# A chunked state scan moved from channels on partitions to states on partitions, 16 chunks in place of 8

### What does this kernel compute?

```python
x_sub = x[:, ::2]                                   # (1, 2048, 256)
x_sub = x_sub * rsqrt(mean(square(x_sub), -1) + EPS) * g_norm
xz = einsum('bld,ed->ble', x_sub, w_in) + b_in
x_proj, gate = split(xz, 2, axis=-1)
c_sum = Cm.sum(axis=0)                              # (64,)
def step(h, xt):                                    # h: (1, 256, 64)
    h = tanh(h * A + xt[:, :, None] * Bm)
    y = h @ c_sum + Dv * xt
    return (h, y)
h_last, ys = scan(step, h0, swapaxes(x_proj, 0, 1))
out = swapaxes(ys, 0, 1) * silu(gate)
out = einsum('bld,ed->ble', out, w_out) + b_out     # then repeated twice along the rows
```

### What does the change do?

The scan runs 16 chunks of 128 steps, so there are 148 steps in a row. The states lie on the partitions: partition = half of the channels and state (2 x 64), and in the free dimension 128 channels by 16 chunks, 2048 elements per partition, cut into four groups of 512. A is turned once.

- x*B comes from TensorE, straight into PSUM: 8 matmuls of 256 columns for each step in fp32r, whose 128 rows hold x and B in high and low parts. For that x is split in two parts (ScalarE and VectorE), written to DRAM (9.7 MB) in three runs and read back in blocks of four steps, 16 DMAs for each block, into a tile of zeros that holds x spread; two such tiles alternate.
- h*A is formed by GpSimd for channels 0 to 87 and by VectorE for 88 to 127. VectorE adds it to the PSUM banks of x*B in place, and ScalarE takes the tanh of them, 512 elements at a time.
- y is formed in each step by four float32 matmuls of 512 columns, each with a weight matrix 32 wide that writes its own 32 partitions (a column group); they accumulate 16 steps in a bank, which VectorE then transposes in 32x32 blocks and adds to Dv*x.
- In the stage before, the projections of x come first and those of the gate after; the diagonal matrices go. The zeroing of the inbox and the loads of x for `project_out` move into the scan.

```diff
--- before.py
+++ after.py
@@ -21,12 +21,16 @@
 NT = T // P
 NPAIR = TP // P
 CH = 512
-CHUNKS = 8
+CHUNKS = 16
 LEN = TP // CHUNKS
 WARM = 20
-BL = 12
-RING_X = 4
-XW = WARM + TP + LEN - BL + 2 * BL
+XW = WARM + TP + LEN
+BX = 4
+BY = 16
+JR, RR = 16, 8
+X_RUNS = ((0, 8), (8, 32), (32, (WARM + LEN) // BX))
+RUN_ORDER = (0, 2, 1)
+HELD = 32
...
+        def x_parts(i):
+            b0, b1 = X_RUNS[i]
+            return held[:, b0:b1] if b1 <= HELD else late[:, 0:b1 - b0]
+
+        def x_part(i, part, h):
+            return x_parts(i)[:, :, part, h, :].rearrange("p b (t c) -> p b t c", c=CHUNKS)
+
+        def x_steps(i, h):
+            b0, b1 = X_RUNS[i]
+            over = k.xpT[:, h, b0 * BX:b0 * BX + TP].rearrange("p (c l) -> p c l", l=LEN)[:, :, 0:(b1 - b0) * BX]
+            return over.rearrange("p c (b t) -> p b t c", t=BX)
...
+            sp.wait_ge(b_low, DH)
+            sp.dma_start(a["b_rows"], bexp[:, :, :, :, :, :].rearrange("p u q h g s -> p (u q h g s)").bitcast(F32)).then_inc(b_saved, 16)
+            sp.wait_ge(b_saved, 16)
+            for j in range(JR):
+                sp.dma_start(k.Bw[RR * j:RR * j + RR, :, :].bitcast(F32),
+                             a["b_rows"].rearrange("(m j) (r e) -> j r m e", j=JR, r=RR)[j]).then_inc(k.b_in, 16)
+            sp.wait_ge(x_low, DH)
+            for u in range(2):
+                save_x(sp, k, a, 0, u, x_parts(0))
+            sp.wait_ge(cleared, 2)
+            sp.wait_ge(k.rows_saved[0], 32)
+            for blk in range(2):
+                load_x_rows(sp, k, a, blk)
+            for n, i in enumerate(RUN_ORDER[1:]):
+                sp.wait_ge(x_low, DH * (n + 2))
+                for u in range(2):
+                    save_x(sp, k, a, i, u, x_parts(i))
             sp.dma_start(a["x_proj"].rearrange("(h p) t -> p h t", p=P), k.xpT[:, :, WARM:WARM + TP]).then_inc(k.x_saved, 16)
-            sp.wait_ge(ab_in, 64)
+            sp.wait_ge(ab_in, 48)
+            sp.wait_ge(k.rows_saved[len(X_RUNS) - 1], 32)
...
+            dve.wait_ge(meansq, NC)
+            for n, i in enumerate(RUN_ORDER):
+                for h in range(DH):
+                    dve.wait_ge(x_high, DH * n + h + 1)
+                    dve.tensor_tensor(x_part(i, LOW, h).bitcast(F32R), x_steps(i, h), x_part(i, HIGH, h), ALU.subtract).then_inc(x_low, 1)
+            dve.wait_ge(summed, 1)
+            dve.tensor_copy(k.A2[:, :], ps[:, 0, 0:P]).then_inc(copied, 1)
+            dve.tensor_copy(k.csum[:, 0, :], ps[:, 2, 0:NS]).then_inc(copied, 1)
+            dve.tensor_copy(k.csum[:, 1, :], ps[:, 2, 0:NS]).then_inc(copied, 1)
+            dve.wait_ge(y_zero, 1)
+            for h in range(DH):
+                rows = slice(h * NS, (h + 1) * NS)
+                spots = k.Wy[rows, :, :].rearrange("p t m -> p (t m)")[:, h:h + (BY - 1) * (2 * BY + DH) + 1:2 * BY + DH]
+                dve.tensor_copy(spots, ps[rows, 1, 0:1].to_broadcast([NS, BY])).then_inc(copied, 1)
...
+            for i in RUN_ORDER:
+                for h in range(DH):
+                    act.activation(x_part(i, HIGH, h).bitcast(F32R), x_steps(i, h), ACT.Copy).then_inc(x_high, 1)
...
+def save_x(eng, k, a, i, u, parts):
+
+    b0, b1 = X_RUNS[i]
+    rows = 2 * DH * BX * CHUNKS
+    eng.dma_start(a["x_rows"][b0:b1, :, u * rows:(u + 1) * rows].rearrange("b p e -> p b e"),
+                  parts.rearrange("p b q h e -> p b (q h e)")).then_inc(k.rows_saved[i], 16)
+
+
+def load_x_rows(sp, k, a, blk):
+
+    for j in range(JR):
+        sp.dma_start(k.X[RR * j:RR * j + RR, blk % 2, :, j, :].bitcast(F32),
+                     a["x_rows"][blk].rearrange("(m j) (r e) -> j r m e", j=JR, r=RR)[j]).then_inc(k.rows_in[blk % 2], 16)
...
+    STEPS = WARM + LEN
+    NBX = STEPS // BX
+    NBY = LEN // BY
+    G = 4
+    GD = P // G
+    GW = GD * CHUNKS
+    POOL_D = 88
+    RING = 3
...
+        def u(g):
+            return ps[:, 4 + g, :].rearrange("p (d c) -> p d c", c=CHUNKS)
+
+        def state(t, d0, d1):
+            return hist[:, t % RING, d0:d1, :]
+
+        @block.sync
+        def _(sp):
+            loaded = 0
+            for blk in range(2, NBX):
+                for i, (b0, b1) in enumerate(X_RUNS):
+                    if b0 == blk and i:
+                        sp.wait_ge(k.rows_saved[i], 32)
+                sp.wait_ge(xb_ready, G * BX * (blk - 1))
+                load_x_rows(sp, k, a, blk)
+                if blk >= 12 and loaded < NG_LN:
+                    for i in range(1, len(X_RUNS)):
+                        if loaded == 0:
+                            sp.wait_ge(k.rows_saved[i], 32)
+                    rows = slice(loaded * LNG // 2, (loaded + 1) * LNG // 2)
+                    sp.dma_start(k.stream[:, :, :].rearrange("p (i j) c -> p i (j c)", j=2)[:, rows, :],
+                                 a["x"].rearrange("(i p j) c -> p i (j c)", p=P, j=2)[:, rows, :]).then_inc(k.x_in[loaded], 16)
+                    if loaded == 0:
+                        sp.wait_ge(k.zeros_ready, 1)
+                    sp.dma_start(a["inbox"][loaded * 1024:(loaded + 1) * 1024, :].rearrange("(s p) c -> p s c", p=P),
+                                 k.zeros[:, :].unsqueeze(1).to_broadcast([P, 8, D])).then_inc(k.inbox_zeroed, 16)
+                    loaded += 1
...
+        @block.tensor
+        def _(pe):
+            def products(t):
+                blk, tl = t // BX, t % BX
+                if tl == 0:
+                    pe.wait_ge(k.rows_in[blk % 2], 16 * JR * (blk // 2 + 1))
+                for g in range(G):
+                    if t:
+                        pe.wait_ge(h_ready, G * (t - 1) + g + 1)
+                    for m in (2 * g, 2 * g + 1):
+                        half = (m % 2) * JR * CHUNKS
+                        last = pe.matmul(ps[:, 4 + g, half:half + JR * CHUNKS], k.Bw[:, m, :],
+                                         k.X[:, blk % 2, m, :, tl * CHUNKS:(tl + 1) * CHUNKS], start=True, stop=True)
+                    last.then_inc(xb_ready, 1)
+
+            def outputs(t):
+                n = t - WARM
+                by, tl = n // BY, n % BY
+                if tl == 0 and by >= 2:
+                    pe.wait_ge(y_turned, by - 1)
+                pe.wait_ge(h_ready, G * (t + 1))
+                for g in range(G):
+                    last = pe.matmul(ps[GD * g:GD * (g + 1), 1 + by % 2, :], k.Wy[:, tl, :],
+                                     state(t, GD * g, GD * (g + 1)).rearrange("p d c -> p (d c)"), start=(tl == 0), stop=(tl == BY - 1))
+                last.then_inc(y_step, 1)
+
+            pe.wait_ge(k.b_in, 16 * JR)
+            for t in range(STEPS + 1):
+                if t < STEPS:
+                    products(t)
+                if t - 1 >= WARM:
+                    outputs(t - 1)
+            pe.wait_ge(counted, 1)
+            pe.matmul(ps[:, 4, 0:1], k.ones[:, :], count[:, :], start=True, stop=True).then_inc(summed, 1)
+
+        @block.gpsimd
+        def _(pool):
+            for t in range(1, STEPS):
+                for g, (d0, d1) in enumerate(pool_parts):
+                    pool.wait_ge(h_ready, G * (t - 1) + g + 1)
+                    pool.tensor_tensor(ha[:, d0:d1, :], state(t - 1, d0, d1),
+                                       k.A2[:, d0:d1].unsqueeze(2).to_broadcast([P, d1 - d0, CHUNKS]), ALU.mult).then_inc(pool_ha, 1)
...
-            def steps(B, slot):
-                for t in range(BL):
-                    prev = hist[:, slot, t - 1] if t else hist[:, 1 - slot, BL - 1]
-                    for i in range(NG):
-                        n = NG * BL * B + NG * t + i
-                        if isinstance(n, int) and n < NG:
-                            dve.wait_ge(h_zero, 1)
-                        else:
-                            dve.wait_ge(h_ready, n - NG + 1)
-                        dve.tensor_tensor(part(ha, i), part(prev, i), over_chunks(A, i), ALU.mult).then_inc(ha_ready, 1)
-                    for i in range(NG):
-                        n = NG * BL * B + NG * t + i
-                        dve.wait_ge(xb_ready, n + 1)
-                        dve.wait_ge(ha_ready, n + 1)
-                        dve.tensor_tensor(u(i), part(ha, i), part(xb[:, t % RING_X], i), ALU.add).then_inc(u_ready, 1)
...
+            def decay(t):
+                dve.wait_ge(h_ready, G * t)
+                dve.tensor_tensor(ha[:, POOL_D:P, :], state(t - 1, POOL_D, P),
+                                  ps[:, 0, POOL_D:P].unsqueeze(2).to_broadcast([P, P - POOL_D, CHUNKS]), ALU.mult).then_inc(dve_ha, 1)
+
+            def add(t, g):
+                dve.wait_ge(xb_ready, G * t + g + 1)
+                if g < NPP:
+                    dve.wait_ge(pool_ha, NPP * (t - 1) + g + 1)
+                if GD * (g + 1) > POOL_D:
+                    dve.wait_ge(dve_ha, t)
+                dve.tensor_tensor(u(g), u(g), ha[:, GD * g:GD * (g + 1), :], ALU.add).then_inc(u_ready, 1)
+
+            def turn_y(by):
+                dve.wait_ge(y_step, BY * (by + 1))
```

(131 more changed lines are left out.)

165 lines of the change are left out of this document (58 added, 107 removed).

### Where does the old version spend its time?

One profiled execution on the slowest core, in us unless ns is written; L12 is line 12 of the kernel. 1 busy time (PEld: TensorE's weight loads), 2 busy tenths in 40 slices (PEclk: granted clock), 3 DMA queues, 4 the chain that ended last, 5 costly groups with the idle time before them and its releaser, 6 DMA issues. The chain is left out here.

```text
span 3874.9 us, 70241 instructions
## 1 busy us (share of the span) xinstructions
PE 3287.9 (85%) x25098; PEld 2263.6 (58%) x25098; DVE 2945.5 (76%) x5069; ACT 2034.3 (52%) x4097; POOL 1178.3 (30%) x1412
## 2 busy tenths in 40 slices
PE   4677777770899957699999999999999955999997
PEld 1677777750788856343444444444444434888886
DVE  7999999851344337688898888989889425888888
ACT  3444444410544423266777878888888832333333
POOL 5888888626212244000111111212111120000000
PEclk7788888885999978588999999999999977999998
DMA  4000000023222136410303121220300000000001
GB/s 138 1 1 0 0 0 0 0 81 135 89 87 87 54 107 208 77 21 8 46 13 46 21 39 25 38 40 22 45 15 13 12 20 13 13 8 12 12 12 44
DMA packets 85929, 155.27 MB, mean 40 GB/s; under 512 B 16703, under 2 KB 53587, under 8 KB 83712
## 3 DMA queue, kind: packets, MB, share of 16 engines
q1 hardware_dynamic: 65344, 108.45, 11.5%
q0 software_dynamic: 19584, 42.14, 3.5%
q10 hardware_dynamic: 768, 1.57, 0.3%
HBM read 92.83 MB, written 59.51 MB: 39 GB/s over the span
## 5 line engine op out<-in xcount | busy, mean ns | idle before, releaser
L1782 DVE TENSOR_REDUCE row_max<-psum 128x2 f32<-128x1024 f32 (+2 forms) x1152 | 1271.3, 1133 | 184.6 <-PE psum L1656 126.6
L1735 ACT ACTIVATE probs_T<-psum 128x512 f32<-128x512 f32 (+3 forms) x2304 | 1154.8, 562 | 324.4 <-PE psum L1680 179.1
L370 PE MATMUL psum<-h_hist,stream 128*128 128x192 f32 x2816 | 527.5, 355 | 205.5 <-ACT h_hist L351 205.5
L1700 PE MATMUL psum<-probs_T,v_all 128*17 128x256 f32 (+1 forms) x8704 | 690.9, 385 | 3.6 <-issue 1.8
L1656 PE MATMUL psum<-k_rows,q_rows 48*128 48x512 f32 (+3 forms) x2304 | 646.7, 467 | 39.3 <-DVE row_max L1782 22.4
L1680 PE MATMUL psum<-q_rows,k_rows 50*128 50x512 f32 (+3 forms) x2304 | 674.4, 432 | 2.0 <-DMA q_rows<-max_parts 2.0
L325 POOL TENSOR_TENSOR x_times_b<-x_slab,B_sb 128x384 f32<-128x384 f32 (+1 forms) x828 | 623.8, 818 | 80.1 <-DVE psum L276 73.8
L370 PEld LDWEIGHTS psum<-h_hist,stream 128*128 128x128 f32 x2816 | 521.1, 211 | 212.4 <-ACT h_hist L351 132.6
L351 ACT ACTIVATE h_hist<-psum 128x384 f32<-128x384 f32 (+1 forms) x828 | 339.6, 453 | 359.3 <-DVE psum L276 359.3
L1680 PEld LDWEIGHTS psum<-q_rows,k_rows 50*128 50x128 f32 x2304 | 328.8, 190 | 249.7 <-ACT probs_T L1735 207.2
L1656 PEld LDWEIGHTS psum<-k_rows,q_rows 48*128 48x128 f32 x2304 | 276.6, 193 | 259.9 <-issue 165.4
(11 more groups left out here) (213 smaller groups left out, 3239.2 us busy)
## 6 DMA issues: line engine op xcount, KB each, us to landing
w_raw<-in_w SPq DMA_DIRECT2D x16, 1024.0 KB, 8.1
qk_rows<-qk_split SPq DMA_DIRECT2D x64, 256.0 KB, 3.2
q_rows<-qk_rows SPq DMA_DIRECT2D x42, 256.0 KB, 12.0
k_rows<-qk_rows SPq DMA_DIRECT2D x42, 256.0 KB, 16.9
inbox<-zeros SPq DMA_DIRECT2D x8, 1024.0 KB, 10.4
xe_sb<-inbox SPq DMA_DIRECT2D x8, 1024.0 KB, 5.9
outbox<-ye_sb POOLq DMA_DIRECT2D x8, 1024.0 KB, 10.3
o_raw<-o_acc POOLq DMA_DIRECT2D x64, 128.0 KB, 2.0
```

What stands on the lines that cost most here:

```text
L370: last = pe.matmul(ps[:, 1 + j, 0:BL * DH * CHUNKS], diag[:, s, :], hist[:, j, :, :, :].rearrange("p t h (s c) -> p (t h) s c", s=NS)[:, : ...
L1700: last = pe.matmul(ps[at:at + HD + 1, 7, lo:HALF], k.v[:, kt, 2 * (n // 4) + j, :], pt[:, u % RING_P, j, HALF * half + lo:HALF * (half + 1 ...
L1735: act.activation(pt[:, u % RING_P, j, o:CH], ps[:, S_BANKS + at_item % RING_ST, o:CH], ACT.Exp, scale=SCALE).then_inc(taken, 1)
L1782: dve.tensor_reduce(mx[:, n % 4, heads[0]:heads[-1] + 1, QT * c + i % QT, mm], ps[:, banks, 0:width], AX.X, ALU.max).then_inc(maxed, 1)
```

### How fast was the old version?

| | us |
|---|---|
| time, median of 3 runs | 3863.86 (3861.02 to 3903.1) |
| span of the profiled execution | 3874.9 |
| its own time | not listed apart from the three: 3903.1, 3861.02, 3863.86 |
| TensorE busy, whole span | 3287.9 (85%) |
| VectorE busy | 2945.5 (76%) |
| ScalarE busy | 2034.3 (52%) |
| GpSimd busy | 1178.3 (30%) |
| mean granted TensorE clock | 0.900 of full speed |

### Did it help?

New time over old: 0.948, so faster.

| | before | after |
|---|---|---|
| time, median | 3865.2 us (3861.0 to 3903.1, 4 runs) | 3677.7 us (3667.3 to 3692.5, 4 runs) |
| span of the profiled execution | 3874.9 us | 3666.9 us |
| its granted TensorE clock, mean | 0.900 | 0.924 |

The ratio of after to before is 0.948, 95% interval 0.942 to 0.955: 5.2% faster, 187.5 us between the medians. The two profiled spans differ by 208.0 us.

A forecast was written before the change was run, and what follows sets the result against it. The prediction took VectorE to bound the scan before, and GpSimd and VectorE to run nearly level after. Its sum was 3864 - 206 (scan) + 35 (start) + 25 (stall) - 8 (preloaded rows) = 3710 us, range 3635 to 3810.

The forecast's parts named there:

- the steps of the scan: Scan's steps in a row, with y: forecast to fall from 714 to 508 us, by 206.
- the start: Before the scan: splitting x, writing the first run and reading two blocks delay its start by some 35 us.
- a stall for x: Early scan: remaining writes of x and x_proj stand ahead of the next blocks, 40 us against 27; 25 us of stall.
- the preloaded rows: Rows of x for `project_out`, loaded during the scan: forecast to give back 8 us.
- The price of a step: One scan step afterwards: VectorE 3.16 us, GpSimd at most 3.29, nearly level and handing over group by group; taken as 3.35.
- TensorE stayed off the path: Scan step: four matmuls for y run side by side in 1 to 1.5 us, so TensorE stays below 3 us.
- the named rival for a slower kernel: Scan: y's four matmuls don't overlap, 4.0 us, 5.1 per step, kernel about 3960 us; slower by over 1%: chance 0.08.

### Why was the prediction right, and where its terms were off?

The forecast was 3710 us with a range of 3635 to 3810; measured were 3677.7. The large term of the sum, the steps of the scan, held within 7 us; the three small ones were mis-sized (the start, a stall for x, the preloaded rows), and one was missing (the end of the scan). Between the profiled executions the gain was 208.0 us where 154 were forecast. Of the 54 us too few, 25 are a stall that did not come, 19 the end of the scan and 13 the start.

**The main cause.** The steps in a row fell from 705.9 to 506.7 us, and that is nearly the whole of the 208.0 us between the profiled spans. VectorE sets the step in both kernels: before, 2.52 us for 276 steps without a gap (busy 705.5 of 705.9 us); after, 3.35 us for 148. A step holds twice the elements (2048 for each partition in place of 1024), but VectorE's share fell from 2 x 1024 x 276 = 565,000 elements for each partition to (2048 + 640) x 148 = 398,000, and from 1656 instructions to 740, because TensorE now forms x*B and GpSimd, freed from it, 88 of the 128 channels of h*A. Moving that border showed it on the chip: with GpSimd at 64 channels the step grew to 3.71 us and the kernel to 3726.3 us, with 96 it fell to 3.04 us, the scan's end came 37.7 us earlier in the trace, and the kernel took 3651.0 us. GpSimd was idle 0.41 us in each step. The forecast had the scan after right (508 us, measured 506.7) and the one before 8 us too long (714 us, measured 705.9): its 2.55 us for a step came from a stretch that already held VectorE's work for y, and 9 us for y were added again.

**The price of a step was right, its reason partly not.** The forecast took 3.16 us for VectorE's instructions and added 0.19 because GpSimd and VectorE would run nearly level and hand over to each other, 3.35 in all; measured were 3.35, and this part of the agreement is luck. The adds came at 0.60 us each as forecast (0.605). But the two did not run level: GpSimd's three pieces took 2.93 us and not 3.29. And there was no cost of the handover: VectorE waited for GpSimd 20.7 us in all, 20.4 of them once at the scan's start. The missing 0.19 us is VectorE's own: its h*A took 0.81 us where 0.74 was taken, since nothing overlapped its end, and then 0.14 us passed before the add that reads it. With GpSimd at 96 channels, where the add behind h*A does not read it, that gap is gone.

**TensorE stayed off the path, by the column groups.** That four float32 matmuls of 512 columns run side by side was read from the column groups of the attention stage (79 ns for 256 columns against 135 without groups), and 1 to 1.5 us were forecast; they took 1.07 us. The reading compared unlike things: the 79 ns are busy time for each record, and a float32 matmul leaves two (8704 records of 4352 matmuls), while the 135 ns are those of an fp32r matmul, which leaves one. The fair comparison is with float32 without groups, 1.95 ns for each column or 499 ns for 256, against 2 x 79 = 158 ns: 3.2 times, by which the four come to an estimated 1.3 us. With all four in one group they took 3.62 us, a step 4.72 us, and the scan's block ended 167.9 us later; that kernel took 3879.2 us in its one run. So the named rival for a slower kernel had the right mechanism, and only the groups keep it away. Its price was too high: 5.1 us for a step, and 3960 us, for which y was counted in all 148 steps and not in the 128 that form it (by its own numbers some 3920 us).

The Trainium skill, TensorEngine Tiling (Array Packing), section Tiling Modes, says under Key Properties that different tiles can load weights and multiply in parallel. Its section Overview gives, under Theoretical Speedup, up to 4 times where a dimension is 32 or less. This trace agrees and shows 3.62 / 1.07 = 3.4 times for these float32 matmuls.

**The start: forecast +35 us, measured +22.1.** The first run of x was written and two blocks read while the gate was still projected, so that only part of it was exposed. What remained was not the data of the first blocks: SyncE needed 8.5 us to issue two writes of 3 MB and 9.0 us for that of x_proj, and the stage could not end before. With the write of the second run and that of x_proj issued within the scan instead, the scan began at 67.1 us in place of 79.3.

**The stall for x: forecast 25 us, measured 0.6.** VectorE waited only 0.6 us for x*B in the whole scan. The forecast took 243 GB/s for the writes, from a stretch of the attention stage with other transfers; the DMA engines moved 340 to 350 GB/s here, and had done the last write at about 90 us, when SyncE issued the third block (90.7 us). The late start had also moved that need back. When the start was moved 12.2 us forward, 4.3 us of such a stall appeared.

**The end of the scan was left out: -19.0 us.** Before the change, TensorE still had a whole block of y to form when the last step was done, 24.1 us for 64 float32 matmuls (763.1 to 787.2); after it, y follows each step and 1.07 us remain. This step was not in the forecast and is a tenth of the gain.

**The preloaded rows of x: forecast -8, measured about -1.6** (789.9 to 889.7 us from the start of the output projection to the first scatter before, 593.8 to 692.0 after). The stage still waited 5.1 us for its weights and 3.9 for its bias.

By terms: steps -199.2 us (forecast -206, with what y adds), start +22.1 (+35), stall 0 (+25), end of the scan -19.0 (0), preloaded rows -1.6 (-8), and -10.3 in stages that nothing touched (0), 7.5 of them in the attention stage.

**What 16 chunks bring.** With the new layout and 8 chunks the kernel took 3973.2 us, more than before the change: the granted clock stayed at 0.50, and TensorE, busy without a gap, needed 2.91 us for a step. With the same 8 chunks and each product's columns moved twice, the clock was 1.00, the step 1.99 us and the kernel 3765.3 us. VectorE waited 5.0 us for TensorE there, which is the most that the doubled columns cost it. So at the full clock the layout and the division of work alone save 128 us of the steps (703.6 to 575.4), and 16 chunks another 70 (to 505.3); without 16 chunks the layout as written loses to the old kernel.

### What carries over to other kernels?

In a recurrence where one vector engine is never idle, count the elements that it passes over and its instructions, and not the steps: with steps half as many and twice as wide only 70 of 575 us went, while the new layout and division of work, with one product moved to TensorE so that GpSimd could take over a share of VectorE's, was worth 128. How much of the 128 is the layout's and how much the division's, no run here separates. Move the border between two vector engines in both directions on the chip, since the one that seems level with the other may have slack (here 8 channels more on GpSimd ended the scan 38 us earlier). And look at what still runs when the last step is done, and at who has to issue the DMAs before a stage may end: both are costs of a stage that no row of its steady state shows.

### What did the runs show of the hardware that was not expected?

- TensorE worked at a granted clock of 0.50 (1.2 GHz) for the 784 us of the scan's steps with 8 chunks, from about 100 us on with matmul records that follow each other without a gap. It did more work in less time when each product moved its columns twice: clock 1.00, y of a step 0.64 us against 1.08. With 16 chunks and y in one column group its records left no gap either (200.00 of 200 us), and the clock was 1.00. In the kernel with 16 chunks the clock was 0.50 from the scan's start, after 19.3 us without work, until y began at 151.2 us, and 1.00 from 155 us on; there nothing waited for TensorE, and the steps took 3.35 us at either clock. The Trainium skill, TensorE: Matmul & The Clock Gate, Part 1, says that the clock gate follows how busy the engine has recently been, with the half clock as the idle state. The half clock after the 19.3 idle us agrees. The 8-chunk run does not: there an engine that its records call busy kept the half clock, and the measurement decides. What in the activity made the difference stays open.
- SyncE was held up by issuing: three DMAs, two of 3 MB and one of 2, held its queue for 17.5 us while the DMA engines were busy all the time at 340 to 350 GB/s, where two earlier writes of 1 MB each were issued in 1.0 us (at 41.3 us). The stage that ended with these issues ended late, though nobody needed the data yet.
